# Routing of the 64-expert layer, moved tile by tile into the attention ahead of it

**Profiler page.** The page is one execution under the profiler, slowest core; times in us unless marked ns, Lnnn a source line. Parts: engine busy times, 40 slices in busy tenths (PEclk is TensorE's granted clock), DMA queues, the critical chain, the costliest instruction groups (busy, mean ns, idle before and its releaser), DMA issues. The chain is left out here.

```text
span 2412.3 us, 48540 instructions
## 1 busy us (share of the span) xinstructions
PE 2199.6 (91%) x19151; PEld 1648.9 (68%) x19151; DVE 1097.8 (46%) x3060; ACT 337.3 (14%) x783; POOL 245.7 (10%) x303
## 2 busy tenths in 40 slices
PE   6999899999429999999997999999999999888698
PEld 5887689898328788888884666766766766455443
DVE  3666323232563444444442554554554544465523
ACT  0000011111001111111111222212221222111010
POOL 0000000000003343333331000000000000000102
PEclk8999999999659999999998999999999999999799
DMA  7223520000606999999996212212212113400044
GB/s 249 68 70 123 174 84 1 0 0 2 236 22 222 318 327 331 329 332 330 330 308 180 84 36 100 83 35 100 83 35 100 65 52 122 183 19 19 28 127 152
DMA packets 83176, 329.09 MB, mean 136 GB/s; under 512 B 10928, under 2 KB 11568, under 8 KB 73745
## 3 DMA queue, kind: packets, MB, share of 16 engines
q1 hardware_dynamic: 63216, 277.80, 32.1%
q0 software_dynamic: 18720, 47.96, 7.6%
q10 hardware_dynamic: 1152, 2.10, 0.2%
HBM read 278.04 MB, written 51.18 MB: 136 GB/s over the span
## 5 line engine op out<-in xcount | busy, mean ns | idle before, releaser
L574 PEld LDWEIGHTS psum<-work,arena 128*128 128x128 f32 x3072 | 355.6, 193 | 31.9 <-issue 31.0
L574 PE MATMUL psum<-work,arena 128*128 128x128 f32 x3072 | 356.2, 276 | 1.4 <-ACT work L1583 1.4
L358 PEld LDWEIGHTS psum<-work,arena 128*128 128x128 f32 x2560 | 294.2, 195 | 9.3 <-issue 7.0
L358 PE MATMUL psum<-work,arena 128*128 128x128 f32 x2560 | 295.0, 278 | 3.6 <-DMA arena<-in_q 1.9
L649 PE MATMUL psum<-work,arena 128*128 128x257 f32 x1024 | 233.8, 382 | 0.8 <-DVE arena L1289 0.8
L364 PE MATMUL psum<-arena,work 128*128 128x512 f32 x448 | 212.7, 629 | 20.9 <-DVE small L907 11.9
L672 PE MATMUL psum<-work 128*128 128x512 f32 x512 | 225.7, 594 | 6.0 <-ACT work L1498 5.2
L1498 ACT COPY work<-psum 128x512 f32<-128x512 f32 (+1 forms) x214 | 112.9, 553 | 812.6 <-PE psum L295 706.3
L1716 POOL TENSOR_TENSOR small<-small 128x1 f32<-128x1 f32 x136 | 77.7, 571 | 1415.2 <-issue 901.6
L649 PEld LDWEIGHTS psum<-work,arena 128*128 128x128 f32 x1024 | 190.6, 191 | 28.0 <-issue 1.2
L582 PE MATMUL psum<-arena,work 128*128 128x512 f32 x384 | 182.0, 610 | 2.0 <-DVE work L1240 2.0
(11 more groups left out here) (227 smaller groups left out, 2208.4 us busy)
## 6 DMA issues: line engine op xcount, KB each, us to landing
arena<-in_experts SPq DMA_DIRECT2D x64, 2304.0 KB, 10.1
expert_rows<-work SPq DMA_DIRECT2D x8, 2304.0 KB, 9.4
work<-in_ctxT SPq DMA_DIRECT2D x32, 514.0 KB, 4.3
work<-in_ctx SPq DMA_DIRECT2D x32, 512.0 KB, 3.9
work<-in_ctx_tail SPq DMA_DIRECT2D x32, 450.0 KB, 3.4
arena<-in_experts SPq DMA_DIRECT2D x8, 1024.0 KB, 17.2
arena<-in_qkv SPq DMA_DIRECT2D x1, 6144.0 KB, 19.1
work<-expert_rows SPq DMA_DIRECT2D x21, 256.0 KB, 2.7
```

The source lines that it names most:

```text
L358: done = nc.tensor.matmul(to[:, n * P:(n + 1) * P], w[:, j, at:at + P], src[:, j * P:(j + 1) * P], start=(j == 0), stop=(j == KD - 1))
L574: done = nc.tensor.matmul(to[:, n * P:(n + 1) * P], w[:, at:at + P], xgT[e % 2][:, j * P:(j + 1) * P], start=(j == 0), stop=(j == KD - 1))
```

**Starting point.**

- median of 3 runs: 2409.91 us (2407.17 to 2411.99)
- the profiled execution: 2414.08 us, span of its instructions 2412.3 us
- TensorE matmul busy: 2199.6 us (91%)
- VectorE busy: 1097.8 us (46%)
- mean granted TensorE clock: 0.951 of 2.4 GHz
- gated attention: about 305 to 619 us of the span
- routing: about 619 to 715 us
- experts: about 715 to 1300 us

**Task.**

```python
x = x + L0_xattn(layernorm(x), ctx, ctx)      # 16 heads of 64, causal
x = x + L0_attn(layernorm(x))                 # 16 heads of 64, causal, window 128, out * sigmoid(gate)
x = x + L0_moe(layernorm(x))                  # 64 experts, top 8, capacity 128
x = x + L1_xattn(layernorm(x), ctx, ctx)
x = x + L1_attn(layernorm(x))                 # 16 heads of 32, rotary, slopes
x = x + L1_moe(layernorm(x))                  # 8 experts, top 2
```

**Patch.** Routing is cut into pieces and put inside the gated attention's tiles: tile i's rows are routed in the step that projects tile i+2. Each of six steps turns the routed rows after the queries and keys, multiplies them with the router after the mix, and counts the places after the output projection. Tile 6 is routed in the attention's last, shorter step, and tile 7 in what is left of `route_*`. The routed rows have buffers of their own (`xr`, `xrT`) and are turned through the TP banks, with ScalarE's copies. `posm`, `slotinfo` and the experts' buffers move in SBUF; the small routing buffers lie where wq1 will lie, so that wq1's load moves behind the end of all routing.

```diff
-        self.per_proj = self.first_proj + 2 + 2 * rope
-        self.per_tp = self.parts + self.halves * sum(w in self.by_act for w in kinds) + 4 * rope
+        self.per_proj = self.first_proj + 2 + 2 * (rope or gated)
+        self.per_tp = self.parts + self.halves * sum(w in self.by_act for w in kinds) + 2 * gated + 4 * rope
...
+        (logit, prob, sel, ranked, chosen, wsel, wrest, eq, selb, cumb, xr, xrT) = carve(
+            arena, 29696, EXPERTS, EXPERTS, EXPERTS, TOPK, TOPK, EXPERTS, EXPERTS, TOPK * EXPERTS,
+            EXPERTS // 2, EXPERTS // 2, D, D)
...
+        def turn_routed(pe, c):
+            c.xr.add()
+            wait(pe, s_xr, c.xr.value())
+            for part in range(2):
+                pe_transpose(pe, c, [xr[:, (part * 2 + j) * P:(part * 2 + j + 1) * P] for j in range(2)])
+            return c.tp.value()
+
+        def router_logits(pe, c, turned):
+            wait(pe, s_tp_free, turned)
...
+            pe_project(pe, c, emit)
+
+        def slot_positions(pe, c):
+            c.sel.add()
+            wait(pe, s_sel, c.sel.value())
+
+            def emit(to):
+                nc.tensor.matmul(to[:, 0:EXPERTS], tri, selb, start=True, stop=False)
+                return nc.tensor.matmul(to[:, 0:EXPERTS], ones, cumb, start=False, stop=True)
+            pe_project(pe, c, emit)
...
                 queries_keys()
                 if route is not None:
-                    turned_rows = turn_rows(pe, c, route)
+                    turned_rows = turn_rows(pe, c, route) if st.rope else turn_routed(pe, c)
                 values()
+                if route is not None and st.gated:
+                    router_logits(pe, c, turned_rows)
...
                 project_out()
                 if route is not None:
-                    positions_in_experts(pe, c)
+                    (positions_in_experts if st.rope else slot_positions)(pe, c)
...
+            if st.gated:
+                tile()
+                pe.wait_ge(s_w["tables0"], 16 * TABLES0)
+                with rounds(pe, TILES - 3, counts + [(c.xr, 1), (c.sel, 1)]):
+                    tile(route=0)
+                tile(turn=False, route=0)
+                turned_rows = turn_routed(pe, c)
+                values()
+                router_logits(pe, c, turned_rows)
+                project_out()
+                slot_positions(pe, c)
+                return
...
         def route_pe(pe, c):
...
+            turned = turn_routed(pe, c)
+            router_logits(pe, c, turned)
+            slot_positions(pe, c)
...
-        def statistics(dve):
...
+        def normalise_routed(dve, i):
+            layernorm(dve, i, xr, s_xr, lambda: wait(dve, s_xn_d, i * 16))
+
+        def take_router_logits(dve, c):
...
+        def choose_slots(dve, c):
...
+            nc.vector.tensor_copy(selb, sel).then_inc(s_sel, 1)
+
+        def note_slots(dve, c, i):
...
+            nc.vector.tensor_copy(info[:, :, 0:3], place.unsqueeze(1).broadcast_to([P, EXPERTS, 3]))
...
+            nc.vector.tensor_tensor(cumb, cumb, selb, ALU.add)
...
             def tile(i, ln=True, rest=False, tails=SEQS, route=None):
                 if route is not None:
-                    normalise_rows(dve, route)
+                    (normalise_rows if st.rope else normalise_routed)(dve, route)
...
                 take_out()
+                if route is not None and st.gated:
+                    take_router_logits(dve, c)
...
                 if "v" not in st.by_act:
                     take("v")
...
+                if route is not None and st.gated:
+                    choose_slots(dve, c)
...
                 softmax(i + 1, between, lambda: add_to_x(i, 1))
                 if route is not None:
-                    take_places(dve, c, route)
+                    (take_places if st.rope else note_slots)(dve, c, route)
...
+            if st.gated:
+                nc.vector.memset(cumb, 0.0)
+                tile(0)
+                dve.wait_ge(s_w["tables0"], 16 * TABLES0)
+                tile(1, route=0)
+                with rounds(dve, TILES - 4, counts + [(c.route, 1)]) as i:
+                    tile(i + 2, route=i + 1)
+                tile(TILES - 2, ln=False, route=TILES - 3)
+                normalise_routed(dve, TILES - 2)
+                take_out()
+                take_router_logits(dve, c)
+                choose_slots(dve, c)
+                for half_ in range(2):
+                    add_to_x(TILES - 1, half_)
+                dve.drain()
+                nc.vector.tensor_copy(step, step).then_inc(s_end["attn0"], 1)
+                normalise_routed(dve, TILES - 1)
+                note_slots(dve, c, TILES - 2)
+                return
...
         def route_dve(dve, c):
...
+            take_router_logits(dve, c)
+            choose_slots(dve, c)
+            note_slots(dve, c, TILES - 1)
+            dve.drain()
+            nc.vector.tensor_copy(step, step).then_inc(s_routed, 1)
...
+        def take_routed(act, c, i):
+            c.xr.add()
+            wait(act, s_xr, c.xr.value())
+            act.dma_start(xn_d[bass.ds(i * P, P), :], xr).then_inc(s_xn_d, 16)
+            for part in range(2):
+                act_take(act, c, xrT[:, part * 2 * P:(part + 1) * 2 * P])
+            c.route.add()
+            wait(act, s_logit, c.route.value())
+            nc.scalar.activation(prob, logit, ACT.Exp, bias=top, accum_out=rsum).then_inc(s_exp, 1)
...
+                with rounds(act, TILES - 3, [(c.tp, st.per_tp), (c.sm, 1), (c.o, 1), (c.xr, 1), (c.route, 1)]) as i:
+                    take_first()
+                    take_routed(act, c, i)
+                    take_second()
+                    take_xn()
+                    exps()
...
             pool.dma_start(x_d.rearrange("(t p) d -> p t d", p=P), x.rearrange("p (t d) -> p t d", t=TILES)).then_inc(s_x_d, 16)
-            load(wq1, "q1", KD, s_w["q1"])
             load(wk1, "k1", HD // P, s_w["k1"])
             load(wv1, "v1", KD, s_w["v1"])
             pool.wait_ge(s_xn_d, 16 * TILES)
+            pool.wait_ge(s_routed, 1)
+            load(wq1, "q1", KD, s_w["q1"])
             pool.wait_ge(s_x_d, 16)
```

More of the change, by code:

```diff
@@ L309, in pe_turn_xn, with emit @@
                 pe_project(pe, c, emit, banks)
+        def turn_routed(pe, c):
[7 more added lines that the diff above has]
+            def emit(to):
+                for j in range(KD):
+                    done = nc.tensor.matmul(to[:, 0:EXPERTS], xrT[:, j * P:(j + 1) * P],
+                                            router0[:, j * EXPERTS:(j + 1) * EXPERTS], start=(j == 0), stop=(j == KD - 1))
+                return done
+            pe_project(pe, c, emit)
+        def slot_positions(pe, c):
+            c.sel.add()
+            wait(pe, s_sel, c.sel.value())
+            def emit(to):
+                nc.tensor.matmul(to[:, 0:EXPERTS], tri, selb, start=True, stop=False)
+                return nc.tensor.matmul(to[:, 0:EXPERTS], ones, cumb, start=False, stop=True)
+            pe_project(pe, c, emit)
         def turn_rows(pe, c, i):
@@ L472, in tile @@
                 if route is not None:
-                    turned_rows = turn_rows(pe, c, route)
+                    turned_rows = turn_rows(pe, c, route) if st.rope else turn_routed(pe, c)
                 values()
+                if route is not None and st.gated:
+                    router_logits(pe, c, turned_rows)
                 if rest:
                     rest_values()
-                turned = second(turned_rows=None if route is None else turned_rows)
+                turned = second(turned_rows=turned_rows if route is not None and st.rope else None)
                 if rest:
@@ L517, in route_pe @@
         def route_pe(pe, c):
-            def tile():
-                pe_turn_xn(pe, c, 2)
-                wait(pe, s_proj_free, c.proj.value())
-                def logits(to):
-                    for j in range(KD):
-                        done = nc.tensor.matmul(to[:, 0:EXPERTS], xnT[:, j * P:(j + 1) * P],
-                                                router0[:, j * EXPERTS:(j + 1) * EXPERTS], start=(j == 0), stop=(j == KD - 1))
-                    return done
-                def positions(to):
-                    nc.tensor.matmul(to[:, 0:EXPERTS], tri, selb, start=True, stop=False)
-                    return nc.tensor.matmul(to[:, 0:EXPERTS], ones, cumb, start=False, stop=True)
-                pe_project(pe, c, logits)
-                c.sel.add()
-                wait(pe, s_sel, c.sel.value())
-                pe_project(pe, c, positions)
-            pe.wait_ge(s_w["tables0"], 16 * TABLES0)
-            tile()
-            with rounds(pe, TILES - 1, [(c.xn, 1), (c.proj, ROUTE_PROJ), (c.sel, 1)]):
-                tile()
+            turned = turn_routed(pe, c)
+            router_logits(pe, c, turned)
+            slot_positions(pe, c)
         def experts_pe(pe, c):
@@ new lines, in note_slots @@
+        def note_slots(dve, c, i):
```

(29 more changed lines are left out.)

118 lines of the change are left out of this document (45 added, 73 removed).

**Outcome.** The edit saved 1.6% of the run time.

The changed kernel takes 2373.07 us (median of 4 runs, 2369.28 to 2376.15); the kernel before, in the same session, 2410.66 (4 runs, 2407.17 to 2411.99). The ratio is 0.9842, with a 95% interval of 0.9824 to 0.9859, so the gain is clear of the noise: 37.6 us between the medians, 1.6%. In a later session the same two gave 0.9849 (0.9828 to 0.9870). The profiled execution took 2374.14 us with a span of 2372.3, 40.0 less than the span before. The forecast for the median was 2366.8 in a range of 2350 to 2387.

What follows compares the result with a forecast made beforehand. TensorE bounds attention and experts; routing is a chain of short waiting steps. Attention growth 12.6, its late end 11.5 and 40.5 to the experts put their start 43.1 us earlier: 2371.0 profiled, 2366.8 median, range 2350 to 2387.

Steps and rivals of the forecast that it cites:

- the sum: Start of the experts' first gate and up product: 618.8 + 12.6 + 11.5 + 40.5 = 683.4 instead of 726.5, 43.1 us less.
- Part 1: Gated attention: six tiles each grow by 2.1 us on TensorE, 12.6 us in all.
- the wait: In each grown tile, turning the second pair waits for ScalarE to empty the keys' bank: 0.45 us.
- the logits: In each grown tile, eight router logits loads and products on TensorE: 0.96 us.
- the turning: In each grown tile, four pieces of routed rows turned on TensorE: 0.49 us.
- The covers: In each grown tile, VectorE's added 12.6 us costs nothing, hidden with 6, 3 and 2.8 us over.
- D: Rival: VectorE's added chain stands in line with TensorE in the attention tiles; fully exposed 75.6 us more, 2442; slower half 0.03.
- C: Rival: each grown attention tile drops TensorE's clock, slowing the projection by 1.74 us, 10.4 in six: 2377.2 us; chance 0.16.
- Part 2: Attention's end: tile 6's routing isn't hidden and holds up the last projection, so the signal comes 11.5 us late.
- Part 3: From attention's signal to experts: transfers outlast tile 7's routing (27.7 us); the first product starts 40.5 us after the signal.
- the gather stands behind it: GpSimd's queue before the experts: the first gather, 256 KB, lands 0.7 us after wq1, which lands at signal + 37.9.
- the bound of 44.8: Upper bound on the first expert product after the signal, if the gather needs its own least latency of 5.0 after wq1.

Runs made afterwards that it cites:

- the first experiment: GpSimd's memset and drain moved ahead of its first transfer, nothing else, against the changed kernel: 2372.13 us.
- the three edits: Changed kernel with tile 6's turning after mix and projection, mix before turning in middle tiles, three weight loads behind the third gather: 2359.61 and 2349.70 us.

**Why the prediction was right.**

**The direction and the size** held: 40.0 us between the profiled executions, where the sum had 43.1; by it the execution would have taken 2371.0, and it took 2374.14. The forecast of the median took off another 4.2 us, by which the profiled execution of the kernel before was slower than its median; for the changed kernel that is 1.1, and the median came 6.3 above the forecast. The product came at 684.16 for a forecast of 683.4. That closeness is luck: the signal came 1.9 us earlier than forecast (640.97 for 642.9), and the product 2.7 us further behind it (43.2 for 40.5).

**Part 1** is right, nearly term by term. The tile grew by 2.15 us (forecast 2.1), the wait is 0.46 (0.45), the logits 0.95 (0.96); the turning cost some 0.75 instead of 0.49, since it is split, and the places 0.06 instead of 0.2. The covers are 5.8, 2.79 and 4.11 us for the 6, 3 and 2.8 forecast. No wait of TensorE between 310 and 600 us is for VectorE, so D is refuted, and the granted clock of 1.00 refutes C. The rule of the Trainium skill named there (TensorE: Matmul & The Clock Gate, section HAM oscillation — how this bites in real kernels) didn't bite in a wait of 0.46 us; after the 7.55 us wait at 625.97, with a granted clock of 0.50 from 626 to 632 us, a turning of the same four pieces takes 1.11 us, where it takes 0.66 in the middle tiles of the run with the mix first: the trace agrees with that section there.

**Part 2** is right, 10.3 us instead of 11.5. (The last scores moved by 11.8 us, of which six tiles make 12.9 and an earlier start, told below, takes off 0.9; the signal moved by 22.15.) From the second addition to the signal it is 22.15 us for a forecast of 23.3: the notes took 2.5 (3.1), normalising 4.55 (4.7), the projection 8.26 (8.8), and the mix 0.2 more than forecast, with a wait for issue in it (an idle time for which the profile shows no cause).

**Part 3** has the mis-sized term: "the gather stands behind it [...] 0.7 us". The step before it was right (wq1 landed at signal + 36.6 for a forecast of 37.9, the routing ended at signal + 16), and so was the step after it (1.9 from the landing to the product). But from wq1's landing to the gather's it took 682.2 - 677.6 = 4.6 us: GpSimd left its drain 0.5 us after the landing and issued the gather 0.7 later, and the gather then needed 3.4 of its own. So the queue did hold the gather, and the 0.7 is right for the queue alone: in the first experiment the gather landed 0.6 us behind wq1. The drain held it longer. The product came at signal + 43.2 instead of 40.5, inside the bound of 44.8, which had been worked out for such a gather. The prediction followed every DMA of GpSimd's queue and passed over the two instructions between them, the memset and the drain.

**What the sum left out.** Ahead of the stage, the profile of before has a gap that the one of after lacks (the last section comes back to it). First the kernel before, then the changed kernel, timelines of TensorE:

```profile
293.82 0.46 PE L416 MATMUL psum<-work 32*64 32x32 f32 x15 [9.16 <-issue]
```

```profile
300.76 1.11 PE L296 MATMUL psum<-ident,work 128*128 128x128 f32 x4 [6.08 <-DVE work L857]
302.34 16.59 PE L385 MATMUL psum<-work,arena 128*128 128x128 f32 x128 [0.46 <-ACT work L1526]
```

The 9.16 us are gone, but VectorE's layernorm is next: TensorE waits 6.08 us for that, starts 2.9 us earlier at a window clock of 0.50, and its first 128 products take 16.59 us for 14.56. Net 0.9 us earlier. Inside the experts 4.6 us more were won, up to the next stage: the kernel before had late gathers of 2.24 and 1.14 us, the changed kernel one of 0.95. Two profiles of one kernel differ by more than that (7.7 and 0.5 us in the two of the three edits), so this can't be put down to the change either. And 6.9 us were given back behind the experts, 5.2 of them after the second attention's first value projection (334.7 us before, 339.9 after). In five runs with the same code on TensorE that stretch took 339.9, 341.8, 340.9, 334.2 and 335.6 us, so the 5.2 can't be put down to the change. (By what was expected of it, the changed kernel's second run alone, with 341.8 us, would have put them down to the change; the other runs take that back.) Waits for issue there summed to between 10.2 and 12.6 us in these five, to between 8.6 and 11.4 in the seven other changed kernels, and to 5.4 in the one profile of before; whether that part belongs to the change stays open.

**What to carry to other kernels.**

When work between two stages is taken away, list all that its time had been hiding, also on engines that did none of it: here 8 MB of transfers, and a zero fill with a drain that cost 15.5 us of GpSimd's time once loads were still under way. Then keep apart what can be reordered for nothing: the drain ahead of the loads, the first gathers ahead of loads that are needed much later, the signal ahead of work that isn't needed for it. An experiment that moves only the start of the transfers, or only the end of the compute, shows which of two chains decides.

**What was not expected of the hardware.**

**GpSimd's drain waits for transfers.** Behind a memset of 0.10 us (0.12 in one) the engine stood until all transfers that it had issued were in: it went on at 678.06, 677.33, 675.69, 668.00 and 674.12, and the last transfer landed at 677.6, 676.9, 675.3, 667.6 and 673.7, in five runs (two of the changed kernel, the one with wq1 alone behind the gathers, the one with tile 6's turning moved, and the one with the mix first).

**GpSimd's transfers land in the order of issue.** In each of the thirteen profiles the landings of GpSimd's 161 transfers stand in the order of their issue, as far as different semaphores tell them apart: those of the loads, the scatters and the two halves of the gathers do. wq1 landed 36.6 us after the signal, whether it had been issued 17.6 or 22.7 us after it. The Trainium skill (DMA: Bandwidth & Descriptors, section Issuing engines are not separate DMA queues) has transfers interleave whichever engine starts them; a gather of 256 KB that was issued 13.9 us ahead of a load's landing, on that load's issuer, didn't pass it. That speaks of one issuer alone: no run here moved a load to another.

**Waits for issue come and go.** The 9.16 us wait of the kernel before is absent in one profile of the changed kernel and stands at 7.5 us in the other; over all twelve profiles of changed kernels it is absent in seven and 6.8 to 7.5 us in five. The Trainium skill (Runtime: NRT & Kernel Launch, section Instruction fetch mechanics) tells of stalls when a taken branch leaves the instructions that are already on chip. No run here shows that this was the cause.
